# The second weight's absolute sum moved ahead of a sign pass, the third's split in two

### What does this kernel compute?

```python
def weight_quant(w):                      # layers 1 and 2: the mean is over the whole weight
    scale = 1.0 / clip(mean(abs(w)), 1e-05)
    return clip(round(w * scale), -1.0, 1.0) / scale

def bitlinear158(x, w, b):
    return einsum('bsd,od->bso', act_quant(rms_norm(x)), weight_quant(w)) + b

def L2_ffn(x, w1, b1, ln_g, ln_b, w2, b2):    # w1: 1024x256, w2: 256x1024
    h = gelu(silu(bitlinear158(x, w1, b1)))
    return bitlinear158(layer_norm(h, ln_g, ln_b), w2, b2)

x = x + L0_ffn(L0_cond(x, side, ...), ...)
x = x + L1_ffn(L1_cond(x, side, ...), gamma, W)        # W: 256x256, ternary too
x = x + L2_ffn(L2_cond(x, side, ...), ...)
x = x + L3_ffn(L3_cond(x, side, ...), ...)
```

### Which lines change?

On ScalarE the absolute sum of the second weight's last 1408 columns stands ahead of the first weight's sign pass. The third weight's sum is split: 896 columns behind that sign pass, 1152 behind the second weight's last sign pass, each with a transfer of its own from HBM. On VectorE the carry is copied behind the update of `x`, and the first product's dequantisation factor is computed ahead of the inverse instead of after it. On TensorE the spare matmuls on both sides of the first transpose are gone, with the wait ahead of them.

```diff
+LAST_ABS = 7 * P
+ABS_PIECES = ((0, 0, CH * C), (1, 0, FIRST_ABS), (1, FIRST_ABS, 2 * HID), (2, 0, LAST_ABS), (2, LAST_ABS, HC * C))
...
-            sp.dma_start(raw[2][:], l2_w2).then_inc(ld_w[2], 16)
+            sp.dma_start(raw[2][:, 0:LAST_ABS], l2_w2[:, 0:LAST_ABS]).then_inc(ld_w[2], 16)
+            sp.dma_start(raw[2][:, LAST_ABS:], l2_w2[:, LAST_ABS:]).then_inc(ld_w2b, 16)
...
             square_y(1)
+            weights_abs(2)
             ternary_out(0, 1)
-            weights_abs(2)
+            weights_abs(3)
             act_e.wait_ge(x_ready, 2)
             nc.scalar.activation(t_tok[:], x[:], ACT.Tanh, scale=0.5).then_inc(tanh_ready, 1)
             ternary_out(1, 2, slice(0, HID))
             square_y(2)
             ternary_out(1, 3, slice(HID, 2 * HID))
-            weights_abs(3)
+            weights_abs(4)
...
             mean = sent(weight_mean(1))
-            nc.vector.tensor_copy(carry[:], carry_ps).then_inc(carried, 1)
+            dequant(0)
             after(mean)
             weight_inverse(1)
-            dequant(0)
             dve.wait_ge(out_done, 1)
...
             nc.vector.scalar_tensor_tensor(x[:], out_ps[1], s_(0, DQ), x[:], ALU.mult, ALU.add).then_inc(x_ready, 1)
+            nc.vector.tensor_copy(carry[:], carry_ps).then_inc(carried, 1)
             scan_forward(3, 1, (1,))
...
-                pieces = ((0,), (1, 2), (3,))[i]
+                pieces = ((0,), (1, 2), (3, 4))[i]
...
-            pe.wait_ge(y_ready, 1)
-            warm(2)
             turn_y(1)
-            warm(2)
             pe.wait_ge(w_scale, 1)
             weights_total(1)
...
             pe.wait_ge(w_scale, 2)
+            pe.wait_ge(carried, 1)
             weights_total(2)
```

More of the change, by code:

```diff
@@ L53 @@
 FIRST_ABS = 5 * P
-ABS_PIECES = ((0, 0, CH * C), (1, 0, FIRST_ABS), (1, FIRST_ABS, 2 * HID), (2, 0, HC * C))
+LAST_ABS = 7 * P
+ABS_PIECES = ((0, 0, CH * C), (1, 0, FIRST_ABS), (1, FIRST_ABS, 2 * HID), (2, 0, LAST_ABS), (2, LAST_ABS, HC * C))
 BACK_OF = (0, 1, 0, 2)
@@ L239, in build @@
             sem(n) for n in ("ident_done", "zeros_done", "turns_done", "gamma_done", "dn_zeroed"))
-        ld_w1b = sem("ld_w1b")
+        ld_w1b, ld_w2b = sem("ld_w1b"), sem("ld_w2b")
         ld_late, late_rates, late_args, late_den, late_num, late_decs, carried = (
@@ L490, in weights_abs @@
                 i, lo, hi = ABS_PIECES[j]
-                act_e.wait_ge(ld_w1b if j == 2 else ld_w[i], 16)
+                act_e.wait_ge((ld_w[0], ld_w[1], ld_w1b, ld_w[2], ld_w2b)[j], 16)
                 if j:
```

### Where does the old version spend its time?

One profiled execution on the slowest core, in us unless ns is written; L12 is line 12 of the kernel. 1 busy time (PEld: TensorE's weight loads), 2 busy tenths in 40 slices (PEclk: granted clock), 3 DMA queues, 4 the chain that ended last, 5 costly groups with the idle time before them and its releaser, 6 DMA issues.

```text
span 54.9 us, 997 instructions; the slowest of 8 cores (54.0 to 54.9 us)
## 1 busy us (share of the span) xinstructions
PE 46.9 (85%) x310; PEld 37.5 (68%) x310; DVE 44.2 (80%) x125; ACT 38.8 (71%) x75; POOL 27.5 (50%) x58
## 2 busy tenths in 40 slices
PE   1999799999999999999997991999984569999900
PEld 1886689999789888899874540998451445686600
DVE  3037899688999999997859999799999969999320
ACT  1718568979508899969706999899998798656000
POOL 4704893588899655545849590052039980000000
PEclk9999999999999999999999999999999999999999
DMA  0696898999999899999999999986100000000002
GB/s 0 151 239 152 295 302 262 321 307 327 364 281 207 199 340 418 372 338 343 313 339 310 340 358 328 364 298 269 84 0 0 0 0 0 0 0 0 0 24 72
DMA packets 3273, 11.42 MB, mean 208 GB/s; under 512 B 508, under 2 KB 1196, under 8 KB 2628
## 3 DMA queue, kind: packets, MB, share of 16 engines
q1 hardware_dynamic: 2980, 11.18, 64.7%
q10 hardware_dynamic: 288, 0.19, 1.1%
HBM read 11.23 MB, written 0.13 MB: 207 GB/s over the span
## 4 chain that ended last, share of the span: by engine, by line
PE 44%; DVE 26%; ACT 9%; issue 5%; DMA 5%; POOL 5%
PE ps L1010 12%; PE ps L1029 10%; DMA k_own<-in_k_own_in 5%; ACT w_abs_out L494 3%; DVE wg L724 3%; PE ps L1194 3%; DVE hid L885 3%; DVE hid L890 3%; DVE act L937 2%; DVE bn L878 2%; DVE z_t L870 2%; DVE st L704 2%; POOL raw L373 2%; PE ps L1168 2%; ACT w21q L486 2%
## 5 line engine op out<-in xcount | busy, mean ns | idle before, releaser
L965 PE MATMUL ps<-ones 128*128 128x256 f32 (+1 forms) x52 | 15.5, 431 | 1.7 <-DVE ones L727 1.2
L965 PEld LDWEIGHTS ps<-ones 128*128 128x128 f32 x52 | 9.9, 215 | 5.0 <-DVE ones L727 1.2
L373 POOL TENSOR_SCALAR raw<-raw,w_inv 128x1024 f32<-128x1024 f32 (+1 forms) x5 | 5.2, 1034 | 7.5 <-DVE w_inv L688 4.1
L660 DVE TENSOR_TENSOR_SCAN back<-row,ps 128x255 f32<-128x255 f32 x12 | 7.5, 664 | 0.2 <-ACT row L538 0.2
L1010 PE MATMUL ps<-y,up_w 128*128 128x128 f32 x52 | 6.8, 282 | 0.0
L1010 PEld LDWEIGHTS ps<-y,up_w 128*128 128x128 f32 x52 | 6.1, 192 | 0.2
L1029 PE MATMUL ps<-dn_w,h 128*128 128x256 f32 x26 | 6.0, 382 | 0.0
L656 DVE TENSOR_TENSOR_SCAN mix<-ps,row 128x128 f32<-128x128 f32 x16 | 5.9, 405 | 0.0
L1029 PEld LDWEIGHTS ps<-dn_w,h 128*128 128x128 f32 x26 | 4.8, 190 | 0.6
L494 ACT ACTIVATE w_abs_out<-raw 128x512 bf16<-128x512 f32 (+3 forms) x4 | 4.6, 1154 | 0.0
L574 ACT ACTIVATE act<-ps 128x512 f32<-128x512 f32 (+1 forms) x3 | 1.7, 560 | 2.4 <-PE ps L1010 2.2
(11 more groups left out here) (188 smaller groups left out, 116.3 us busy)
## 6 DMA issues: line engine op xcount, KB each, us to landing
gate_raw<-in_w_gate SPq DMA_DIRECT2D x2, 1024.0 KB, 23.3
raw<-in_l_w SPq DMA_DIRECT2D x1, 1024.0 KB, 16.8
rows<-in_rows_in SPq DMA_DIRECT2D x1, 1024.0 KB, 19.9
lin_raw<-in_w_lin SPq DMA_DIRECT2D x1, 1024.0 KB, 26.4
raw<-in_l_w SPq DMA_DIRECT2D x1, 704.0 KB, 14.6
up_w<-in_w_up SPq DMA_DIRECT2D x1, 688.0 KB, 7.6
dn_w<-in_w_dn SPq DMA_DIRECT2D x1, 640.0 KB, 9.4
up_w<-in_w_up SPq DMA_DIRECT2D x1, 512.0 KB, 8.8
```

Of the source, the lines that this page charges most:

```text
L373: nc.gpsimd.tensor_scalar(raw[i][:, part], raw[i][:, part], w_inv[:, i:i + 1], ROUND, ALU.mult, ALU.add).then_inc(w_round, 1)
L660: return nc.vector.tensor_tensor_scan(back[:, BACK_OF[l], c, k, 0:T - 1][:, ::-1], row[:, c, k, 1:T][:, ::-1], decay(l, c, T - 1), 0.0, AL ...
L965: nc.tensor.matmul(ps[:, bank, 0:w], ones[:, 0:P], ones[:, 0:w], start=True, stop=True)
```

### How long did it take before?

| | before |
|---|---|
| time, median of 3 runs | 56.49 us (56.47 to 56.65) |
| profiled execution | 56.7 us, span 54.9 us on the slowest core |
| spans of the 8 cores | 54.0 to 54.9 us |
| busy share: TensorE, VectorE, ScalarE, GpSimd | 85%, 80%, 71%, 50% |
| granted TensorE clock, mean by core | 0.995 to 1.000 |
| HBM read | 11.23 MB, idle of loads from about 40 us on |

### Faster or slower?

Run time went down by 1.4%.

| | before | changed |
|---|---|---|
| time, median | 56.57 us (56.47 to 56.71) | 55.92 us (55.57 to 57.45) |
| ratio to before | | 0.9855 (0.9805 to 0.9904) |
| span of the slowest core, profiled execution | 54.9 us | 54.2 us |
| spans of the 8 cores | 54.0 to 54.9 us | 53.0 to 54.2 us |

The change made the kernel faster by 1.45%, about 0.82 us (0.0145 x 56.57; by the interval 0.54 to 1.10 us).

What follows compares the result with a forecast made beforehand. The chain was taken to run through the second weight's scale, then ScalarE, with TensorE's work no limit; 0.4 + 0.5 = 0.9 us minus a little for joints gave 55.65 us from 56.49, range 55.35 to 56.05.

Steps and rivals of the forecast that it cites:

- The mean comes earlier only if the sum is earlier and the spare matmuls are gone: Second weight's total: sum 0.7 us ahead and, without spare matmuls, total straight after transposes; mean near 27.5 instead of 28.09.
- 0.4 us for the rounding, the sign passes and the z products together: Layer 2, behind the second weight's earlier mean: 0.4 us of gain taken for these three steps together.
- The 896 columns fit into ScalarE's wait for x, and the 0.51 us idle closes: Third weight's sum on ScalarE: 896 columns take 0.95 us, the other 1152 end near 33.0; VectorE's 0.51 us idle closes.
- The sign pass of the first weight still makes its product: ScalarE's sign pass of the first weight, now behind the long sum, ends near 27.3, in time for its product.
- The carry copy leaves the way to x: On VectorE the carry copy's 0.15 us no longer lies on the way to x.
- The same chain behind it, with loads already landed, so the gain is kept: Behind the change: only the same LayerNorm, third product and gated layer, with loads already landed, so the gain is kept.
- The strongest way to slower: half clock behind 27 us: TensorE without its four spare matmuls halves its clock; products of about 1 us double twice, about 57.6 us; slower 0.04.

### Why was the prediction right?

I forecast 55.65 us, a gain of 0.84; by the ratio the gain was 0.82 us (0.54 to 1.10), and with the changed kernel run again 0.79 us (0.0139 x 56.61). The direction, the size and the cause held, but one term was too small and one step was false. The two errors nearly cancel, so it is luck that the figure came out within 0.02 us.

**Main cause.** The change cuts 1.09 us out of one chain, from layer 1's tanh on ScalarE to VectorE's first `z_t` row in layer 2 (the product of z, the dequantised result of layer 2's first product, with its tanh plus one): 10.91 us before, 9.82 after, on all eight cores. 0.64 us of it are the second weight's mean (4.27 to 3.63 us behind that tanh), 0.46 us the idle time of VectorE behind z (z to `z_t` 1.91 to 1.45 us). The spans follow the chain. Averaged over all cores of the executions behind each ratio, they were shorter than the kernel before's by 0.41 us with the spare matmuls back (its chain was 0.45 us shorter), by 0.67 us with the third sum in one piece (0.57), by 0.90 us with the changed kernel run again, and by 1.06 us with the changed kernel and its last load issued earlier (1.09 both).

**"The mean comes earlier only if the sum is earlier and the spare matmuls are gone."** Right, and shown by taking away either. With the spare matmuls back, the mean was at 4.27 us again on seven of eight cores, although the sum stayed early. With the sum behind the sign pass and the matmuls gone it was at 4.11. Separately they bring 0 and 0.16 us, together 0.64. What each brings in the final time is less sharp: the first of these kernels had a gain of 0.53 us (0.0094 x 56.67), the second of 0.60 us (0.0105 x 56.67).

**"0.4 us for the rounding, the sign passes and the z products together."** This is the term that I mis-sized. I had read 0.59 us off the mean (28.09 to 27.5) and taken off more for what follows. Measured from mean to z, the chain took 4.73 us before and 4.74 us after, so all of the 0.64 us came through; the factor ahead of the inverse delayed the inverse by 0.07 us (0.26 us behind the mean instead of 0.19), of which 0.01 us reached z.

**"The 896 columns fit into ScalarE's wait for x, and the 0.51 us idle closes."** Right: the piece took 0.93 us (0.95 estimated) and ended before the tanh of x could start. The other 1152 columns ended at 32.8 us (33.0 foreseen), before the tanh of z at 32.90. The closed idle time was worth 0.46 us instead of 0.5. With the third sum in one piece the idle time was back, 0.55 us, and `z_t` at 10.34 us.

**"The sign pass of the first weight still makes its product."** Right: it ended at 27.09 on the slowest core, and the product's weight load began at 27.32, behind the total.

**"The carry copy leaves the way to x."** True, but that way was not the one that counted. With the carry copy and the factor in their old places `z_t` came at 9.81 us against 9.82. The chain goes over inverse, rounding and sign passes, and the tanh of x ended at 28.75, before the first sign pass could start at 29.04.

**"The same chain behind it, with loads already landed, so the gain is kept."** This step failed. The loads that I looked at were those of the third weight; the last one, layer 3's `lin_raw`, landed at 38.9 to 41.9 us before the change and at 40.1 to 43.0 after, while GpSimd had come to want it about 1.1 us earlier. On two cores of the changed kernel GpSimd waited 1.2 and 1.3 us, its passes then ran into VectorE's gate pass (1.24 and 1.35 us instead of 0.68), and 0.52 and 0.67 us were given back between `z_t` and the last addition, one of the two being the slowest core of the execution. With that load issued ahead of the gate loads no core waited and this last part took 17.40 us everywhere. With one transfer for the third weight instead of two no core waited either, and the ratio was 0.9779 and, beside the changed kernel's 0.9861 on one chip, 0.9819. 0.9779 and 0.9819 are gains of 1.25 and 1.02 us, about the whole 1.09 of the chain. So the collision costs the cores that it meets 0.23 to 0.89 us (five cores of forty with two transfers), but that it, or the second transfer, is the missing 0.3 us of the time is not shown. The intervals overlap. When the changed kernel was run again its profile had no loss on any core, and its ratio was still 0.9861. The kernel with VectorE's old order had two transfers too, the collision on two cores, and 0.9793. The Trainium skill's page "Perfetto Trace Analysis", section "DMA Optimizations", says that splitting a transfer may let some parts start sooner, and that the whole may end sooner if the DMA engines are generally idle. In this case's traces they were busy to about 40 us (a mean share of 0.82 to 0.92 from 30 to 40 us on cores 1, 5, 6 and 7 of the changed kernel), and nothing started sooner for the split: with one transfer the mean and `z_t` came as early, at 3.63 and 9.82 us.

**"The strongest way to slower: half clock behind 27 us."** It did not come in the changed kernel's two profiles, but it is real next to it. With the sum behind the sign pass and no spare matmuls, TensorE waited 0.30 us for the sum, and on two of eight cores the clock fell to 0.50 (1.2 GHz) for some 3 us. On those cores `z_t` was at 10.99 and 11.32 us instead of 10.30, so 0.69 and 1.02 us late and not the 2 us that I had put on slower products; the time was lost in spare matmuls ahead of the second transposes. Why the clock fell on two cores only, and whether the changed kernel is safe from it because its total no longer waits, is open.

### What carries over to other kernels?

Where two things hold the same instruction (a sum that ends late, and filler queued ahead of its reader), look for both rows before taking one away: each alone may be worth nothing. Cut a long side task so that a part fills an existing wait of its engine, and check that the remainder ends before the next input of the main chain. And when a chain moves forward, compare every later load's landing with the new moment at which it is wanted, on all cores and not on one; splitting a transfer brought nothing here, where nothing started on the first part while the rest was on its way.

### What did the runs show that I had not expected?

- A spare matmul can harm twice. It holds up what is queued behind it, and at half clock it does so for longer: in the kernel with the sum behind the sign pass and no spare matmuls at the first transpose, the ten spare passes took 4.36 us on one core instead of 2.94, the transposes queued behind them started at 32.16 us instead of 31.08 as on another core, and `z_t` came 1.02 us late.
- The mean clock of a whole core says little about its chain. In the changed kernel's profile four cores had a mean of 0.952 to 0.955, with 0.95 in every stretch from 7 to 50 us, and yet 9.82 or 9.83 us from the tanh to `z_t`, where the cores at 1.000 had 9.81 or 9.82. The two cores whose clock fell to 0.50, in the kernel with the sum behind the sign pass, had a higher mean, 0.969, and lost 0.69 and 1.02 us.
- Part of the spread between cores is often laid down by the first load. VectorE's first capping of `k_own` began at 3.04 to 3.77 us in the kernel before and at 4.15 us on one core of the kernel with the last load first; that core came to its last addition at 51.57 us, the others at 50.43 to 50.98. It is not so in every profile: with one transfer for the third weight, the core with the second earliest capping (2.90 us) began its chain latest of all. Which core is the slowest is so decided partly before the change acts, and this blurs gains of 0.2 us in the time that are plain in the distances within the trace.
